# Batch 0 of hs goes to token order by SBUF transfers and 32x32 transposes on VectorE, in a Mamba-2 layer on one core

## The chip, the cores and the metric

The kernel runs on 1 core of a Trainium2 chip. The metric is the device time of one execution in microseconds (us); lower is better. Before the change it is 1607.4 us, the median of 3 runs (1606.33 to 1608.22).

## What is computed

A layer on two sequences of 512 tokens with 512 channels: LayerNorm, then x + mamba2(xn) + ffn(xn). The ffn is small. In the Mamba-2 part there are 128 heads of 64 channels, 8 groups with a state of 128, and chunks of 128 tokens. Cut to what the change touches:

```
proj = xn @ in_proj_w.T ; gate, hBC, dt = split(proj)
hBC = silu(depthwise_conv4(hBC) + conv_b) ; hs, B, C = split(hBC)
X = hs * dt                      # token order: a token is a row
Y_diag = (C B^T * L) X           # L: exp of differences of the decay sums
states = (B * decay_to_end)^T X  # per chunk, then carried over the chunks
Y_off  = C prev_states * exp(A_cs)
y = Y_diag + Y_off + D * hs      # here channels are rows
out = rmsnorm(y * silu(gate)) * norm_w @ out_proj_w.T
```

hs comes out of its projection and its convolution with channels on the partitions and tokens along them. X is needed with tokens on the partitions. So each tile of hs has to be turned.

## The kernel before, in words

Everything is float32; the large products are split in a high and a low part, so that one product is three matmuls (`mm3`, L58; `project`, L160: 12 matmuls of 128x512 for one batch of one tile). The kernel has three programs in a row: the front (L284 to L729: LayerNorm, ffn, dt and its sums, B and C), the loop over the 64 tiles of heads (L765 to L1057), and the back (L1103 to L1324: norm and output product). The change touches the loop; a tile is two heads, 128 channels, and each tile has two batches, b = 0 and 1. `u` in the semaphore counts is 2t + b.

The order on each engine is written out by hand, one list per engine, and the engines meet by semaphores. In iteration n of the loop:

- TensorE (PE, L862) projects hs of tile n for both batches (`fill(n, 0, b)`), makes the `states` of tile n-1 (L835, three matmuls for each batch), projects the gate of tile n-1 (`fill(n-1, 1, b)`), makes the `outputs` of tile n-1 (L843, 14 matmuls for each batch), and turns hs of tile n (`turn_hs`, L827: four 128x128 transposes for each batch, into a PSUM bank).
- VectorE (DVE, L1002): `skip` of tile n-2 (adds D * hs to the output bank, writes `yg`), `scale_hs` of tile n-1 (L949: xd = turned hs * dt, from PSUM), the three taps of the convolution of batch 0 (`conv`, L261), `mix`, `carry`, `mix`, `conv` of batch 1.
- ScalarE (ACT, L917): `drop` (eight short instructions that write the decay exponents of one batch), the first tap of the convolution (L253), `exps`, the split of weights (L154), `silu_hs` (L271) and `silu_gate` (L906).
- GpSimd (POOL, L1046): `decay` of tile n-1 (L1023: xw = xd * decay, needs `scale_hs`), `gating` of tile n-2 (L1040, needs `skip`), `scale_c` of tile n-1 (L1031), then the low part of weights (L158).
- SyncE (SP, L792) issues all transfers of the loop, on one queue: `cs_for` (rows for `drop`, 2 x 512 KB, after the drops of the tile before), `store` (2 x 256 KB, after `gating`), `growth` (2 x 384 KB, after `scale_c`), `load_pair` (weights, 512 KB). In iteration 62 it also loads 2 MB of output weights ahead of `growth` (L801), in iteration 63 the first rows of the back program (L804).

hs is kept twice (tiles of even and odd number); the banks of PSUM are 0 and 1 for hs, 2 and 3 for the gate, 4 and 5 for outputs, 6 and 7 for the turned hs and the states.

Of the kernel before, what the change touches and what calls it, by code (L numbers as in the profile page):

```python
# [26 lines left out]
P = 128  # L27
# [27 lines left out]
SQ = 32  # L55

# [8 lines left out]
def layer_kernel(nc, x, w_pairs, w_dt, params, dt_bias, a_log, norm_w, w_out,  # L65
# [6 lines left out]
    with ExitStack() as top:  # L72
# [48 lines left out]
        with ExitStack() as front:  # L121
# [76 lines left out]
            gate = sb("gate", [P, 2, BATCH, SEQ])  # L198
# [36 lines left out]
            names = ("tap0", "taps", "hs_ready", "gate_ready", "filled", "hs_turned", "xd_ready", "xw_ready",  # L235
# [28 lines left out]

            def conv(dve, t, q, b):

                u = t * 2 + b
                dve.wait_ge(s["tap0"], at("tap0", u))
                taps_rest(dve, hs[:, q % 2, b], hs_bank[:, b], par_of(t), s["taps"], at("taps", u - 1))
# [97 lines left out]
            def _(act):  # L367
# [126 lines left out]
                for b in range(BATCH):  # L494
                    act.wait_ge(s["filled"], at("filled", b))
                    tap_first(act, hs[:, 0, b], hs_bank[:, b], par_of(0), s["tap0"])
# [237 lines left out]
            with ExitStack() as three:  # L734
                sb, _ = alloc(three)
                xd = sb("xd", [P, BATCH, NC, P])
# [8 lines left out]
                y_bank = [bank[:, 4 + b].rearrange("p (c l) -> p c l", l=CH) for b in range(BATCH)]  # L745
# [20 lines left out]
                def _(sp):  # L766
# [15 lines left out]
                    def store(t, b):  # L782

                        sp.wait_ge(s["gated"], at("gated", t * 2 + b))
                        sp.dma_start(gated_dram[t, :, bass.ts(b, SEQ)], yg[:, b]).then_inc(gated_stored[b], 16)

                    for b in range(BATCH):
# [4 lines left out]
                    for n in range(1, TILES + 2):  # L792
# [19 lines left out]
                def _(pe):  # L812
# [14 lines left out]
                    def turn_hs(t, b):  # L827
# [5 lines left out]
                        last.then_inc(s["hs_turned"], 1)  # L833

                    def states(t, b):  # L835
                        u = t * 2 + b
                        after(pe, "xd_ready", u)
                        after(pe, "xw_ready", u)
                        for c in range(NC - 1):
# [20 lines left out]
                    for b in range(BATCH):  # L860
                        turn_hs(0, b)
                    for n in range(1, TILES + 1):  # L862
# [11 lines left out]
                        if n < TILES:  # L874
                            for b in range(BATCH):
                                turn_hs(n, b)

                @block.scalar
                def _(act):
# [20 lines left out]
                    def tap_next(t, b):  # L900
                        u = t * 2 + b
                        after(act, "filled", u)
                        after(act, "skip_added", u - 4)
                        tap_first(act, hs[:, t % 2, b], hs_bank[:, b], par_of(t), s["tap0"])
# [43 lines left out]
                def _(dve):  # L948
                    def scale_hs(t, b):  # L949
                        u = t * 2 + b  # L950
                        after(dve, "hs_turned", u)
# [431 lines left out]
```

## Time and profile before

| | |
|---|---|
| runs | 1607.4 us median (1606.33 to 1608.22) |
| profiled execution | 1606.28 us, span of its instructions 1604.6 us |
| PE busy | 1582.5 us, 99% of the span |
| PE weight load busy | 1340.7 us, 84% |
| ACT, DVE, POOL busy | 1195.6, 1166.5, 823.5 us |
| DMA queue of SP | 251.59 MB, 46.1% of 16 engines' span |
| granted TensorE clock, mean | 0.996 |
| front, loop, back | 0 to 183.6, 183.6 to about 1241, to 1604.6 us |

The first line counts whole executions. The profile is of one execution, whose own time is 1.1 us under the median. Busy times of matmuls overlap, since matmuls are pipelined: the distance between the starts of two matmuls is what a matmul costs PE. Rows of a timeline give the start in us from the span's start, the duration, the engine, the line and the operation with its output and inputs, how many neighbours are merged, and in brackets how long the engine idled ahead of it and what ended that. SPq rows are issues of transfers.

### The profile page before, as it was taken

What the parts mean: (1) busy time and instruction counts of PE and PEld (TensorE: products, weight loads), DVE (VectorE), ACT (ScalarE), POOL (GpSimd) and SP (SyncE); (2) the same over time, 40 slices, a digit from 0 to 9 for tenths busy, and PEclk for the clock granted to TensorE, in tenths of its full rate; (3) what the DMA queues carried; (4) which work ended last, traced back from release to release, by engine and by line L of the source; (5) the groups of instructions that cost most, each with busy time, mean ns of one, the idle gap of its engine ahead of it and who ended that gap; (6) DMA issues with size and microseconds to landing.
All of it is one profiled execution on the core that took longest, in us unless ns stands there. A gap on an engine that the chain in (4) does not pass through costs nothing. (4 is left out here: it accounts for less than half of the span.)

```text
span 1604.6 us, 28358 instructions
## 1 busy us (share of the span) xinstructions
PE 1582.5 (99%) x10364; PEld 1340.7 (84%) x10364; DVE 1166.5 (73%) x1991; ACT 1195.6 (75%) x2300; POOL 823.5 (51%) x506
## 2 busy tenths in 40 slices
PE   8999999999999999999999999999998999999999
PEld 7788888888888888888888888888886788888887
DVE  6877667677676767767676776767677888888874
ACT  4675688888888888888888888888888554454441
POOL 2243377676777767677776767777677000000000
PEclk9999999999999999999999999999999999999999
DMA  3022355545454554646455454545556843344411
GB/s 128 27 92 67 113 164 170 192 154 206 147 193 169 171 191 160 200 148 191 170 174 188 156 206 146 200 161 179 183 156 231 306 153 119 129 154 158 157 53 53
DMA packets 125897, 253.40 MB, mean 158 GB/s; under 512 B 8768, under 2 KB 44736, under 8 KB 123584
## 3 DMA queue, kind: packets, MB, share of 16 engines
q1 hardware_dynamic: 125760, 251.59, 46.1%
q8 instruction: 84, 1.38, 0.3%
q14 instruction: 53, 0.43, 0.1%
HBM read 212.76 MB, written 38.80 MB: 157 GB/s over the span
## 5 line engine op out<-in xcount | busy, mean ns | idle before, releaser
L60 PE MATMUL bank<-x_hi,w_hi 128*128 128x512 f32 x1152 | 462.5, 401 | 0.0
L62 PE MATMUL bank<-x_hi,w_lo 128*128 128x512 f32 x1152 | 449.8, 390 | 0.0
L61 PE MATMUL bank<-x_lo,w_hi 128*128 128x512 f32 x1152 | 448.8, 390 | 0.0
L261 DVE SCALAR_TENSOR_TENSOR hs<-bank,par,hs 128x511 f32<-128x511 f32 (+2 forms) x384 | 287.2, 748 | 175.2 <-ACT hs L253 166.2
L886 ACT ACTIVATE em<-rows,cs_tok 128x128 f32<-128x128 f32 x1024 | 311.8, 388 | 2.9 <-DMA rows<-cs_rows 2.9
L1036 POOL TENSOR_TENSOR cg<-grow,c_ch 128x768 f32<-128x768 f32 x128 | 295.3, 2325 | 2.8 <-DMA grow<-cs_grow 2.8
L158 POOL TENSOR_TENSOR w_lo<-w_raw,w_hi 128x1024 fp32r<-128x1024 f32 x73 | 224.0, 3069 | 105.3 <-ACT w_hi L154 105.3
L62 PEld LDWEIGHTS bank<-x_hi,w_lo 128*128 128x128 f32 x1152 | 216.5, 188 | 46.3
L61 PEld LDWEIGHTS bank<-x_lo,w_hi 128*128 128x128 f32 x1152 | 217.3, 189 | 40.8 <-issue 0.5
L60 PEld LDWEIGHTS bank<-x_hi,w_hi 128*128 128x128 f32 x1152 | 217.2, 188 | 40.5 <-issue 0.5
L1027 POOL TENSOR_TENSOR xw<-xd,to_end 128x384 f32<-128x384 f32 x128 | 103.8, 832 | 259.4 <-DVE xd L954 259.4
L963 DVE TENSOR_TENSOR em<-em,cb 128x1024 f32<-128x1024 f32 x128 | 187.7, 1467 | 1.1 <-ACT em L892 1.1
L253 ACT ACTIVATE hs<-bank,par 128x512 f32<-128x512 f32 x128 | 98.7, 771 | 113.8 <-PE bank L62 113.8
L1185 ACT ACTIVATE g_hi<-g_raw 128x1024 fp32r<-128x1024 f32 x62 | 65.7, 1060 | 156.5 <-PE out_bank L62 149.5
L852 PE MATMUL bank<-em,xd 128*64 128x128 f32 x2048 | 180.5, 276 | 1.8 <-POOL cg L1036 1.8
L986 DVE SCALAR_TENSOR_TENSOR yg<-hs,par,bank 128x512 f32<-128x512 f32 x128 | 95.3, 748 | 118.4 <-PE bank L856 72.3
L1044 POOL TENSOR_TENSOR yg<-yg,gate 128x512 f32<-128x512 f32 x128 | 164.8, 1308 | 1.6 <-DVE yg L986 1.6
L856 PE MATMUL bank<-cg,prev 128*64 128x128 f32 x1536 | 149.3, 273 | 0.0
L852 PEld LDWEIGHTS bank<-em,xd 128*64 128x64 f32 x2048 | 121.6, 137 | 24.6 <-issue 24.2
L892 ACT ACTIVATE em<-em 128x1024 f32<-128x1024 f32 x128 | 134.9, 1054 | 0.0
L977 DVE SCALAR_TENSOR_TENSOR prev<-prev,whole,bank 128x64 f32<-128x64 f32 x512 | 115.3, 278 | 17.3 <-ACT prev L898 12.0
L1278 DVE TENSOR_TENSOR g_lo<-g_raw,g_hi 128x1024 fp32r<-128x1024 f32 x62 | 75.9, 1225 | 52.9 <-ACT g_hi L1185 51.8
(177 smaller groups left out, 2642.8 us busy)
## 6 DMA issues: line engine op xcount, KB each, us to landing
rows<-cs_rows SPq DMA_DIRECT2D x128, 512.0 KB, 5.6
grow<-cs_grow SPq DMA_DIRECT2D x128, 384.0 KB, 7.1
w_raw<-w_pairs SPq DMA_DIRECT2D x73, 512.0 KB, 5.2
gated<-yg SPq DMA_DIRECT2D x128, 256.0 KB, 6.1
g_raw<-gated SPq DMA_DIRECT2D x15, 2048.0 KB, 8.4
cb<-w_out SPq DMA_DIRECT2D x16, 1024.0 KB, 5.1
cb<-x SPq DMA_DIRECT2D x4, 512.0 KB, 5.1
x_plus_ffn<-m_sb SPq DMA_DIRECT2D x8, 256.0 KB, 2.0
```

Source lines behind the costliest of these rows:

```text
L60: pe.matmul(out, a_hi, b_hi, start=first, stop=False)
L61: pe.matmul(out, a_hi, b_lo, start=False, stop=False)
L62: return pe.matmul(out, a_lo, b_hi, start=False, stop=last)
L158: pool.tensor_tensor(w_lo[:, slot], w_raw[:], w_hi[:, slot].bitcast(F32), ALU.subtract).then_inc(ring["lo"], 1)
L261: dve.scalar_tensor_tensor(dst[:, back:], bank[:, 0:SEQ - back], now[:, TAPS - 1 - back:TAPS - back], dst[:, back:], ALU.mult, ALU.add).th ...
L852: last = pe.matmul(y_bank[b][bass.ts(h, HD), c], xd[:, b, c, bass.ts(h, HD)], em[:, b, h, c], start=True, stop=c == 0)
L856: last = pe.matmul(y_bank[b][bass.ts(h, HD), c], prev[:, b, c - 1, bass.ts(h, HD)], cg[:, b, h, c - 1], start=False, stop=True)
L886: act.activation(em[:, b, h, c], rows[:, b, h, bass.ts(c, CH)], ACT.Relu, scale=-1.0, bias=cs_at(t, b, c, h)).then_inc(s[DROPS[b]], 1)
L892: act.activation(em[:, b], em[:, b], ACT.Exp, scale=-1.0).then_inc(s["exp_done"], 1)
L963: dve.tensor_tensor(em[:, b].rearrange("p h c l -> p h (c l)"), em[:, b].rearrange("p h c l -> p h (c l)"), cb[:, b, q:q + 1].rearrange("p ...
L1036: pool.tensor_tensor(cg[:, b].rearrange("p h c l -> p h (c l)"), grow[:, b], c_ch[:, t % G, b:b + 1].rearrange("p b c l -> p b (c l)").to_ ...
L1044: pool.tensor_tensor(yg[:, b], yg[:, b], gate[:, t % 2, b], ALU.mult).then_inc(s["gated"], 1)
```

## The change

Batch 0 of hs no longer goes through TensorE. ScalarE writes its Silu with the 32-token squares of each chunk apart (`by_square`), SP copies it within SBUF with four transfers (`spread`) into `hs_rows`, and VectorE transposes 32x32 squares of that into `xd` (`square_hs`) and then scales `xd` in place. The convolution of batch 0 runs in a buffer of its own (`hs_pre`), the outputs of batch 0 are laid in their bank by squares as well, and the gated result of batch 0 is put back into token order by GpSimd, in the `gate` buffer, from where it is stored. GpSimd's order changes: `gating` ahead of `decay`. Batch 1 goes as before.

```diff
@@ -262,16 +264,28 @@
+            in_order = lambda a: a.rearrange("p (c j s) -> p c j s", j=SQS, s=SQ)
+            by_square = lambda a: a.rearrange("p (j c s) -> p c j s", j=SQS, s=SQ)
+            by_block = lambda a: a.rearrange("p (j x) -> p j x", j=SQS)
...
             def silu_hs(act, t, par_t, b):
                 u = t * 2 + b
                 act.wait_ge(s["taps"], at("taps", u))
-                act.activation(hs[:, par_t, b], hs[:, par_t, b], ACT.Silu).then_inc(s["hs_ready"], 1)
+                if b:
+                    act.activation(hs[:, par_t, b], hs[:, par_t, b], ACT.Silu).then_inc(s["hs_ready"], 1)
+                else:
+                    after(act, "skip_added", u - 4)
+                    act.activation(by_square(hs[:, par_t, b]), in_order(hs_pre[:]), ACT.Silu).then_inc(s["hs_ready"], 1)
@@ -742,7 +757,8 @@
-                y_bank = [bank[:, 4 + b].rearrange("p (c l) -> p c l", l=CH) for b in range(BATCH)]
+                y_bank = [by_square(bank[:, 4]), bank[:, 5].rearrange("p (c l) -> p c l", l=CH)]
@@ -782,8 +798,17 @@
+                    def spread(t):
+
+                        after(sp, "hs_ready", 2 * t)
+                        if t:
+                            sp.wait_ge(hs0_turned, t)
+                        for j in range(SQS):
+                            sp.dma_start(hs_rows[bass.ts(j, SQ)], hs[:, t % 2, 0, bass.ts(j, NC * SQ)]).then_inc(hs_spread, 16)
+
+                    spread(0)
                     for b in range(BATCH):
                         cs_for(0, b)
@@ -805,6 +830,7 @@
                         if n < TILES:
                             for b in range(BATCH):
                                 growth(n, b)
+                            spread(n)
                         if n + 2 <= TILES:
                             load_pair(sp, G + n + 2)
@@ -857,8 +885,7 @@
-                    for b in range(BATCH):
-                        turn_hs(0, b)
+                    turn_hs(0, 1)
@@ -872,8 +899,7 @@
                         if n < TILES:
-                            for b in range(BATCH):
-                                turn_hs(n, b)
+                            turn_hs(n, 1)
@@ -900,13 +926,19 @@
...
                     def silu_gate(t, b):
                         u = t * 2 + b
                         act.wait_ge(gate_filled, u + 1)
-                        after(act, "gated", u - 4)
+                        if b:
+                            after(act, "gated", u - 4)
+                        elif t >= 2:
+                            act.wait_ge(gated_stored[b], (t - 1) * 16)
@@ -946,12 +978,23 @@
+                    def square_hs(t):
+                        u = t * 2
+                        dve.wait_ge(hs_spread, (t + 1) * SQS * 16)
+                        after(dve, "y_full", u - 2)
+                        after(dve, "xw_ready", u - 2)
+                        dve.transpose(xd[:, 0].rearrange("p c (q i) -> p i c q", q=SQ),
+                                      hs_rows[:].rearrange("p i (c s) -> p i c s", s=SQ)).then_inc(hs0_turned, 1)
+
                     def scale_hs(t, b):
...
-                        dve.tensor_tensor(by_head(xd[:, b]), by_head(turn_bank[b]),
+                        dve.tensor_tensor(by_head(xd[:, b]), by_head(turn_bank[b] if b else xd[:, b]),
                                           head(dt[:, NC * b:NC * (b + 1)], t).to_broadcast([P, NC, 2, HD]),
                                           ALU.mult).then_inc(s["xd_ready"], 1)
@@ -1003,6 +1049,7 @@
                             for b in range(BATCH):
                                 skip(n - 2, b)
+                        square_hs(n - 1)
                         for b in range(BATCH):
                             scale_hs(n - 1, b)
@@ -1041,14 +1088,18 @@
...
+                            pool.tensor_tensor(in_order(gate[:, t % 2, b]), by_square(yg[:, b]), in_order(gate[:, t % 2, b]),
+                                               ALU.mult).then_inc(s["gated"], 1)
 
                     for n in range(1, TILES + 1):
-                        for b in range(BATCH):
-                            decay(n - 1, b)
                         if n >= 2:
                             for b in range(BATCH):
                                 gating(n - 2, b)
+                        for b in range(BATCH):
+                            decay(n - 1, b)
```

`SQ` is 32 and `SQS` is 4. `states` of batch 0 gets the wait for `prev_steps` that `turn_hs` had.

On PE, from the outputs of batch 1 of one tile to the states of the next; between the two stand 24 matmuls of the projections, left out here by "...". Before:

```order
L852 MATMUL bank<-em,xd 64x128 x2
L856 MATMUL bank<-cg,prev 64x128 x2
L832 MATMUL bank<-ident,hs 128x128 [waits b3_prev_steps,b3_hs_ready]
L832 MATMUL bank<-ident,hs 128x128 x3
L832 MATMUL bank<-ident,hs 128x128 [waits b3_prev_steps,b3_hs_ready]
L832 MATMUL bank<-ident,hs 128x128 x3
...
L840 MATMUL bank<-xw,b_tok 128x128 [waits b3_xw_ready,b3_xd_ready]
```

Now, with the outputs of batch 0 written as four runs of 32 columns:

```order
L880 MATMUL bank<-em,xd 64x4x32 x2
L884 MATMUL bank<-cg,prev 64x4x32 x2
L880 MATMUL bank<-em,xd 64x128 [waits b3_grown,b3_skip_added,b3_prev_steps,b3_m_ready]
L880 MATMUL bank<-em,xd 64x128 x3
...
L858 MATMUL bank<-ident,hs 128x128 [waits b3_prev_steps,b3_hs_ready]
L858 MATMUL bank<-ident,hs 128x128 x3
...
L868 MATMUL bank<-xw,b_tok 128x128 [waits b3_prev_steps,b3_xw_ready,b3_xd_ready]
```

One group of four transposes of two is gone, and nothing took its place on PE. On DVE, from the last tap of one tile to the first tap of the next, before:

```order
L986 SCALAR_TENSOR_TENSOR yg<-hs,par,bank 128x512 [waits gated_stored0,b3_y_full]
L986 SCALAR_TENSOR_TENSOR yg<-hs,par,bank 128x512 [waits gated_stored1,b3_y_full]
L954 TENSOR_TENSOR xd<-bank,dt 128x512 [waits b3_xw_ready,b3_y_full,b3_hs_turned] x2
L261 SCALAR_TENSOR_TENSOR hs<-bank,par,hs 128x511 [waits b3_tap0]
```

Now:

```order
L1032 SCALAR_TENSOR_TENSOR yg<-hs,par,bank 128x512 [waits b3_gated,b3_y_full]
L1032 SCALAR_TENSOR_TENSOR yg<-hs,par,bank 128x512 [waits gated_stored1,b3_y_full]
L986 STREAM_TRANSPOSE xd<-hs_rows 128x4x128 [waits b3_xw_ready,b3_y_full,hs_spread]
L997 TENSOR_TENSOR xd<-xd,dt 128x512 [waits hs0_turned]
L997 TENSOR_TENSOR xd<-bank,dt 128x512 [waits b3_xw_ready,b3_y_full,hs1_turned]
L263 SCALAR_TENSOR_TENSOR hs_pre<-bank,par,hs_pre 128x511 [waits b3_tap0]
```

The transpose and its wait for the transfers stand ahead of both scalings and of the taps. On SP's queue, one iteration of the change:

```order
L796 DMA rows<-cs_rows 128x2x512 [waits b3_drops0]
L801 DMA gated<-gate 128x512 [waits b3_gated]
L801 DMA gated<-yg 128x512 [waits b3_gated]
L789 DMA grow<-cs_grow 128x2x384 [waits b3_grown] x2
L809 DMA hs_rows<-hs 32x4x128 [waits hs0_turned,b3_hs_ready]
L809 DMA hs_rows<-hs 32x4x128 x3
L150 DMA w_raw<-w_pairs 128x1024 [waits w_lo_done]
```

The four transfers stand behind `growth` and ahead of the weights; the other six issues are in the order they had.

## Rows read from the trace of the kernel before

**Rows 1.** the page: busy times, and SP's queue (packets, MB, share of 16 engines)

```profile
PE 1582.5 (99%) x10364; PEld 1340.7 (84%) x10364; DVE 1166.5 (73%) x1991; ACT 1195.6 (75%) x2300; POOL 823.5 (51%) x506
...
q1 hardware_dynamic: 125760, 251.59, 46.1%
```

**Rows 2.** timeline of PE over one iteration of the loop

```profile
614.22 1.09 PE L832 MATMUL bank<-ident,hs 128*128 128x128 f32 x8
615.07 0.47 PE L60 MATMUL bank<-x_hi,w_hi 128*128 128x512 f32 x1
...
620.63 1.50 PE L840 MATMUL bank<-xw,b_tok 128*128 128x128 f32 x12
621.89 0.48 PE L60 MATMUL bank<-x_hi,w_hi 128*128 128x512 f32 x1
...
630.72 0.99 PE L832 MATMUL bank<-ident,hs 128*128 128x128 f32 x7
```

**Rows 3.** timeline of DVE, same iteration

```profile
615.00 1.28 DVE L954 TENSOR_TENSOR xd<-bank,dt 128x512 f32<-128x512 f32 x2
618.92 2.32 DVE L261 SCALAR_TENSOR_TENSOR hs<-bank,par,hs 128x511 f32<-128x511 f32 x3 [2.63 <-ACT hs L253]
```

**Rows 4.** timeline of POOL, same iteration

```profile
615.77 1.62 POOL L1027 TENSOR_TENSOR xw<-xd,to_end 128x384 f32<-128x384 f32 x2 [3.92 <-DVE xd L954]
```

**Rows 5.** timeline of ACT, same iteration

```profile
609.86 0.63 ACT L274 ACTIVATE hs<-hs 128x512 f32<-128x512 f32 x1
...
611.86 0.63 ACT L274 ACTIVATE hs<-hs 128x512 f32<-128x512 f32 x1
...
618.10 0.78 ACT L253 ACTIVATE hs<-bank,par 128x512 f32<-128x512 f32 x1 [1.76 <-PE bank L62]
```

**Rows 6.** timeline of SP's issues, same iteration

```profile
606.61 0.94 SPq L785 DMA_DIRECT2D gated<-yg  x2
...
611.88 0.34 SPq L149 DMA_DIRECT2D w_raw<-w_pairs  x1
```

**Rows 7.** source line L773, `growth`, same iteration (durations in ns, starts, landing in us)

```profile
L773 SPq DMA_DIRECT2D grow<-cs_grow x2: 600/611/622, 607.6 to 608.4; - x2
...
DMA to landing us min/median/max: 7.4/7.5/7.6
```

**Rows 8.** source line L149, `load_pair`, same iteration

```profile
DMA to landing us min/median/max: 5.4/5.4/5.4
```

**Rows 9.** source line L773, 200 to 740 us

```profile
L773 SPq DMA_DIRECT2D grow<-cs_grow x65: 473/655/1289, 211.6 to 739.6; - x65
...
DMA to landing us min/median/max: 6.3/7.8/8.4
```

**Rows 10.** source line L773, 740 to 1200 us

```profile
L773 SPq DMA_DIRECT2D grow<-cs_grow x56: 488/656/1390, 739.6 to 1185.7; - x56
...
DMA to landing us min/median/max: 6.4/6.9/7.8
```

**Rows 11.** window in iteration 63: busy PE, PEld, DVE, ACT, POOL, clock, DMA, GB/s

```profile
1225.00:1226.00 1.00, 1.00 (x10) 0.96 (x9) 1.00 (x2) 1.00 (x5) 0.00 (x0) 1.00 1.21 292
```

**Rows 12.** source line L1218, the transposes of the back program

```profile
L1218 DVE STREAM_TRANSPOSE g_turn<-g_red x16: 711/711/714, 1256.5 to 1583.1; 128x512 f32<-128x512 f32 x16
```

**Rows 13.** source line L773 in iteration 62, behind the output weights

```profile
L773 SPq DMA_DIRECT2D grow<-cs_grow x2: 569/631/693, 1203.2 to 1203.9; - x2
...
DMA to landing us min/median/max: 10.6/10.7/10.9
```

**Rows 14.** timeline of PE in iteration 62 to 63

```profile
1208.22 1.09 PE L832 MATMUL bank<-ident,hs 128*128 128x128 f32 x8
```

**Rows 15.** timeline of ACT at the loop's start

```profile
187.96 2.45 ACT L886 ACTIVATE em<-rows,cs_tok 128x128 f32<-128x128 f32 x8 [2.87 <-DMA rows<-cs_rows]
...
200.60 0.63 ACT L274 ACTIVATE hs<-hs 128x512 f32<-128x512 f32 x1 [0.42 <-DVE hs L261]
```

**Rows 16.** timeline of PE, same stretch

```profile
201.72 1.09 PE L832 MATMUL bank<-ident,hs 128*128 128x128 f32 x8
```

More of the change, by code:

```diff
@@ L55 @@
 SQ = 32
+SQS = CH // SQ
 def mm3(pe, out, a_hi, a_lo, b_hi, b_lo, first, last):
@@ L197, in layer_kernel @@
             hs = sb("hs", [P, 2, BATCH, SEQ])
-            gate = sb("gate", [P, 2, BATCH, SEQ])
+            hs_pre = sb("hs_pre", [P, SEQ])
+            hs_rows = sb("hs_rows", [P, P // SQ, NC * SQ])
             two = ExitStack()
@@ L234, in layer_kernel @@
             hs_bank, gate_bank = bank[:, 0:2], bank[:, 2:4]
-            names = ("tap0", "taps", "hs_ready", "gate_ready", "filled", "hs_turned", "xd_ready", "xw_ready",
+            names = ("tap0", "taps", "hs_ready", "gate_ready", "filled", "xd_ready", "xw_ready",
                      "drops0", "drops1", "exp_done", "m_ready", "states_full", "prev0", "prev_steps", "grown", "y_full",
@@ L268, in conv @@
                 dve.wait_ge(s["tap0"], at("tap0", u))
-                taps_rest(dve, hs[:, q % 2, b], hs_bank[:, b], par_of(t), s["taps"], at("taps", u - 1))
+                taps_rest(dve, hs_raw(q % 2, b), hs_bank[:, b], par_of(t), s["taps"], at("taps", u - 1))
             def silu_hs(act, t, par_t, b):
@@ L832, in turn_hs @@
                             last = pe.transpose(turn_bank[b][:, c], hs[:, t % 2, b, bass.ts(c, CH)], ident[:])
-                        last.then_inc(s["hs_turned"], 1)
+                        last.then_inc(hs1_turned, 1)
                     def states(t, b):
@@ L838, in states @@
                         after(pe, "xw_ready", u)
+                        if b == 0:
+                            after(pe, "prev_steps", u - 2)
                         for c in range(NC - 1):
@@ L902, in tap_next @@
                         after(act, "filled", u)
-                        after(act, "skip_added", u - 4)
-                        tap_first(act, hs[:, t % 2, b], hs_bank[:, b], par_of(t), s["tap0"])
+                        if b:
+                            after(act, "skip_added", u - 4)
+                        else:
+                            after(act, "hs_ready", u - 2)
+                        tap_first(act, hs_raw(t % 2, b), hs_bank[:, b], par_of(t), s["tap0"])
                     def silu_gate(t, b):
@@ L948, in _ @@
                 def _(dve):
+                    def square_hs(t):
[5 more added lines that the diff above has]
+                                      hs_rows[:].rearrange("p i (c s) -> p i c s", s=SQ)).then_inc(hs0_turned, 1)
                     def scale_hs(t, b):
                         u = t * 2 + b
-                        after(dve, "hs_turned", u)
-                        after(dve, "y_full", u - 2)
-                        after(dve, "xw_ready", u - 2)
-                        dve.tensor_tensor(by_head(xd[:, b]), by_head(turn_bank[b]),
+                        if b == 0:
+                            dve.wait_ge(hs0_turned, t + 1)
+                        else:
+                            dve.wait_ge(hs1_turned, t + 1)
+                            after(dve, "y_full", u - 2)
+                            after(dve, "xw_ready", u - 2)
+                        dve.tensor_tensor(by_head(xd[:, b]), by_head(turn_bank[b] if b else xd[:, b]),
                                           head(dt[:, NC * b:NC * (b + 1)], t).to_broadcast([P, NC, 2, HD]),
@@ L983, in skip @@
                         after(dve, "y_full", u)
-                        if t:
+                        if b == 0:
+                            after(dve, "gated", u - 2)
+                        elif t:
                             dve.wait_ge(gated_stored[b], t * 16)
-                        dve.scalar_tensor_tensor(yg[:, b], hs[:, t % 2, b],
+                        flat = (lambda a: a) if b else by_block
+                        dve.scalar_tensor_tensor(flat(yg[:, b]), flat(hs[:, t % 2, b]),
                                                  par[:, t, W_D:W_D + 1],
-                                                 y_bank[b].rearrange("p c l -> p (c l)"),
+                                                 flat(bank[:, 4 + b]),
                                                  ALU.mult, ALU.add).then_inc(s["skip_added"], 1)
```

13 lines of the change are left out of this document (10 added, 3 removed).

## The prediction

> **What bounds the kernel now.** I read the page first, to see which engine never rests: PE is busy for 99% of the span [rows 1]. Then the timeline of PE over one iteration of the loop: from the first transpose at 614.22 to that of the next tile at 630.72 is 16.50 us, and the rows follow each other without a gap [rows 2]. The other engines rest once in each iteration and wait for PE or for each other: DVE 2.63 us ahead of the taps, POOL 3.92 us ahead of `decay`, ACT 1.76 us ahead of the first tap [rows 3 to 5]. So in the loop an iteration lasts as long as PE's own work, and work taken from PE is worth its full price as long as what replaces it arrives in time. Last I read the transfers, since the replacement goes through SP's queue, which is far from idle: 46.1% of the span [rows 1], and all of it in one burst in each iteration.
>
> **What PE is relieved of.** Eight transposes take PE from 614.22 to 615.07, 0.85 us, or 0.107 each [rows 2]. Four go: 0.43 us in an iteration. Nothing is added on PE. Its 14 output matmuls of batch 0 write four runs of 32 columns in place of one of 128; no row has such a write, and I take it as free (bounds below, with the rivals).
>
> **What replaces them, and by when.** Take the start of the transposes as the mark (614.22 in the iteration shown). The new chain for batch 0 is: Silu, four transfers, a transpose on DVE, scaling, `decay` on POOL, `states` on PE.
>
> When is it due? PE reaches the states 5.56 us after the first projection (620.63 less 615.07) [rows 2]; with four transposes in front that is mark + 0.43 + 5.56 = mark + 5.99. Back from there: the two decays take 1.62 [rows 4]; POOL starts them 0.77 after the first scaling starts (615.77 less 615.00) [rows 3, 4]; the DVE transpose takes 0.71 by the contiguous ones of the back program [rows 12]. That is 3.10 from landing to the last decay. The states of batch 1 come half of 1.26 us behind those of batch 0 [rows 2], which gives 0.63 back. With a little for the wake-up I take 2.5. **The four transfers have to land by mark + 3.5.**
>
> When do they land? The Silu of batch 0 ends at 610.49, mark - 3.7 [rows 5], so SP can issue early. But it issues behind `growth`, and the queue is full. The second `growth` is issued at 608.4, mark - 5.8, and lands 7.5 us later [rows 7]. Over the loop there are two stretches: until 740 us the median landing is 7.8 us, worst 8.4 (65 issues); after it 6.9 (56 issues) [rows 9, 10]. So `growth` lands at mark + 2.0 in about 32 iterations (worst 2.6), and at mark + 1.1 in about 28.
>
> The transfers behind it are 256 KB. Lower end: the weights, 512 KB, are issued at 611.88 and land after 5.4, at 617.3, 1.3 us behind `growth` [rows 6, 8]; half the bytes is 0.65. Upper end: if the queue's time goes by packets, 125760 packets in 46.1% of 16 engines' span are 94 ns each on an engine [rows 1], and 512 packets of 512 B on 16 engines are 3.0 us. The nearest row is a window in which the loads of L804, also in pieces of 512 B, land: 292 GB/s [rows 11], so 0.9 us. I take 0.9. Landing is then at mark + 2.9 in the early stretch, + 3.5 at worst, and + 2.0 in the late one: just in time.
>
> The Trainium skill says in "SBUF — State Buffer", section "Door 1: The DMA port swizzle (why `[64,N]` ≈ `[32,N]`)", that a transfer over 32 partitions reaches 8 of the 16 ports and tends to about 218 GB/s; each of these four writes 32 partitions. By that an estimate is 1.2 us, landing at mark + 3.2 early in the loop, up to 0.3 too late in its worst tiles, and a sum of about 1587. The trace of before has no transfer over 32 partitions to hold against it.
>
> **Other costs.** The DVE transpose writes floats 16 bytes apart. No row shows that: lower end 0.71, upper end twice that, 1.42; I take 0.71, as the operation reads and writes the same number of elements [rows 12]. At 1.42 the deadline is mark + 2.8, and the early stretch is 0.1 late. DVE gets 0.71 us more in each iteration and stands waiting for the transfers, with the taps of batch 0 queued behind; scaling ends at landing + 2.0, mark + 4.9, where the taps began at mark + 4.7 and would now begin at + 4.3 [rows 3]. The taps slip by 0.6. Who waits for them: the second Silu on ACT (611.86) [rows 5], needed by PE 2.4 us later at 614.22; and ACT's rest of 1.76 shrinks by 0.43 and 0.6, and stays positive. The gating of POOL runs in what was its rest of 3.92 [rows 4]; if it is half as slow again in its new order of 32-token pieces, it is still done before xd comes. ACT's Silu in squares and the longer wait of SP ahead of the weights (0.47 us for each issue by the stores [rows 6], 1.9 in all; the weights are needed 12 us later) cost nothing for the same reason.
>
> **Two places where the cover is gone.** In iteration 62 the 2 MB of output weights stand ahead of `growth`: its issue at 1203.9 lands 10.7 later, at 1214.6, and the transfers 0.9 behind that, at 1215.5 [rows 13]. The mark there is 1208.22 [rows 14] and the deadline 1211.7: PE stands still for 3.8 us. In iteration 63 the wait just before has shifted the mark, so I take nothing. At the start of the loop `spread(0)` stands ahead of the first rows: four issues, 1.9 us, for which ACT was already waiting 2.87 us [rows 15]. ACT's chain from 187.96 to the end of the second Silu at 201.23 moves to 203.1, where PE would want it at 201.72 [rows 16]. Transposes for batch 1 then end at 203.5 in place of 202.6 for both: 1.0 us lost, the first two savings included.
>
> **Sum.** 62 iterations x 0.43 = 26.7 saved; less 3.8, less 1.0: 21.9 us. The profiled execution took 1606.3, so 1584.4; it lies 1.1 under the median of the runs, so against the median 1607.4 - 21.9 = 1585.5. I say 1585, with 1578 (both costs absent) to 1590 for this case alone.
>
> **Rivals.** (1) The transfers are late in every iteration: the wait for them takes the place of PE's transposes. With a cost c for the four, the early stretch is late by 2.0 + c - 3.5, the late one by 1.1 + c - 3.5. Up to c = 1.5 nothing is lost; at c = 2.2 about 32 x 0.7 = 22 us, all of the gain; at the upper end, 3.0, 32 x 1.5 + 28 x 0.6 = 65, and the kernel is slower: 1585 + 65 = 1650. The point from which it decides is 2.2 us. For it speaks that the burst fills the queue and that these are the smallest packets in the loop; against it the 292 GB/s of [rows 11] and that nothing in the four touches HBM. A slow DVE transpose moves the same limit by up to 0.7. I give 0.15 to a partial loss (1590 to 1604), 0.11 to more.
>
> (2) The output matmuls of batch 0 are slowed by their runs of 32. Lower end nothing. Upper end, twice as long, 14 x 0.107 = 1.5 us in each of 64 tiles, 96 us: 1681. It outweighs the gain from 24 ns for each matmul. Nothing in the rows shows one slowed in this way, and every run is still 32 long. The Trainium skill, same page and section, holds that "any non-contiguous PSUM access pattern significantly slows down matmuls"; by that rule this rival is the one that comes true. The runs here break only three times in a matmul, so: 0.05.
>
> (3) The change frees PE but another engine holds the iteration at 16.5 us: ACT rests least, 1.76 us [rows 5]. Its Silu of batch 0 (0.63 us) would have to become three times as long. Near 1608; 0.04, and 0.03 more for losses and gains that happen to cancel.
>
> **How the numbers follow.** The forecast has 0.62. A measurement of this kernel can tell about 0.2%, 3.2 us, from no change. Faster: 0.62 + 0.15 = 0.77. Same: 0.07. Slower: 0.11 + 0.05 = 0.16. The range reaches from 1578 to 1608, over the partial losses and the case of no change, and leaves out the 0.16 and a little at the low end.
>
> **What would show it.** Right: the distance from one group of transposes to the next is 16.07 us; the transfers land 0.9 us behind `growth`; PE shows no idle time ahead of the states but once, near 1200 us, of some 4 us; POOL's first decay starts near mark + 4.5. Wrong: PE idle in most iterations with the releaser POOL xw (rival 1), or output matmuls of batch 0 starting more than 0.107 us apart (rival 2), or DVE's transposes well over 0.71. The forecast falls if the four transfers cost more than 1.5 us behind `growth`.

## The result: 1655.6 us, slower by 3.0%

| | before | after |
|---|---|---|
| runs, median | 1606.9 us (1605.6 to 1608.2) | 1655.6 us (1652.4 to 1657.9) |
| ratio | | 1.0303 [1.029, 1.0316] |
| profiled execution, span | 1606.3, 1604.6 us | 1656.2, 1654.5 us |
| granted TensorE clock, mean | 0.996 | 0.994 |

The forecast of 1585 us missed, with the wrong sign and outside its range. The clock is not the main cause. On the page after the change PE has less to do and is less busy; SP's queue carries more and smaller packets:

```profile
PE 1571.3 (95%) x10108; PEld 1314.2 (79%) x10108; DVE 1345.2 (81%) x2055; ACT 1187.7 (72%) x2300; POOL 774.9 (47%) x506
...
q1 hardware_dynamic: 162624, 268.39, 51.8%
...
L1006 DVE TENSOR_TENSOR em<-em,cb 128x1024 f32<-128x1024 f32 x128 | 302.4, 2362 | 0.3 <-ACT em L918 0.3
...
L986 DVE STREAM_TRANSPOSE xd<-hs_rows 128x512 f32<-128x512 f32 x64 | 70.7, 1104 | 119.0 <-DMA hs_rows<-hs 118.9
```

The third row holds the surprise: `mix` (em = em * cb), an instruction that the change doesn't touch. It took this before, from the groups by line:

```profile
L963 DVE TENSOR_TENSOR em<-em,cb 128x1024 f32<-128x1024 f32 x128 | 187.7, 1467 | 1.1 <-ACT em L892 1.1
```

0.9 us more in each of 128, 115 us of DVE's time. The waits of PE over the whole span (total, times, longest) say where that reaches PE:

```profile
PE bank L858 <- ACT hs L285: 50.6, 46, 1.1
PE bank L868 <- DVE xd L997: 10.7, 12, 3.6
```

PE waits at its transposes for the Silu of batch 1, which the prediction had in time. It does not wait for POOL's xw, the releaser that rival 1 named. In the 60 distances from one group of transposes to the next, between 204.9 and 1237.1 us, 16 are 16.05 to 16.07 us, just the forecast; 15 are 17.13 to 17.20; 29 are longer, up to 18.8. Their sum is 68.6 us over 60 x 16.06. That is the miss: 1584.4 + 68.6 = 1653.0 of the 1656.2 profiled. By the starts of PE's rows some 54 us of it are lost at the transposes and 14 at the states. The granted clock is 1.00 over these 60.

**A disturbed iteration beside a good one.** DVE after, timeline (start, duration); 604 to 614 is disturbed, 621 to 629 is the good one behind it:

```profile
599.05 1.11 DVE L986 STREAM_TRANSPOSE xd<-hs_rows 128x512 f32<-128x512 f32 x1 [0.53 <-DMA hs_rows<-hs]
...
604.66 2.75 DVE L1006 TENSOR_TENSOR em<-em,cb 128x1024 f32<-128x1024 f32 x1
607.34 1.86 DVE L1020 SCALAR_TENSOR_TENSOR prev<-prev,whole,bank 128x64 f32<-128x64 f32 x8
609.12 3.01 DVE L1006 TENSOR_TENSOR em<-em,cb 128x1024 f32<-128x1024 f32 x1
612.05 2.30 DVE L263 SCALAR_TENSOR_TENSOR hs<-bank,par,hs 128x511 f32<-128x511 f32 x3
...
621.81 1.45 DVE L1006 TENSOR_TENSOR em<-em,cb 128x1024 f32<-128x1024 f32 x1
...
625.49 1.22 DVE L1006 TENSOR_TENSOR em<-em,cb 128x1024 f32<-128x1024 f32 x1
```

POOL after, the same stretch:

```profile
602.70 3.63 POOL L1083 TENSOR_TENSOR cg<-grow,c_ch 128x768 f32<-128x768 f32 x2
608.64 2.40 POOL L159 TENSOR_TENSOR w_lo<-w_raw,w_hi 128x1024 fp32r<-128x1024 f32 x1 [2.32 <-ACT w_hi L155]
...
620.34 4.63 POOL L1083 TENSOR_TENSOR cg<-grow,c_ch 128x768 f32<-128x768 f32 x2
625.80 3.16 POOL L159 TENSOR_TENSOR w_lo<-w_raw,w_hi 128x1024 fp32r<-128x1024 f32 x1 [0.83 <-ACT w_hi L155]
```

ACT's Silu of batch 1 and PE's transposes behind it (615.07 disturbed, 631.12 good):

```profile
614.39 0.63 ACT L285 ACTIVATE hs<-hs 128x512 f32<-128x512 f32 x1 [2.90 <-DVE hs L263]
```

```profile
615.07 0.66 PE L858 MATMUL bank<-ident,hs 128*128 128x128 f32 x4 [1.03 <-ACT hs L285]
...
631.12 0.66 PE L858 MATMUL bank<-ident,hs 128*128 128x128 f32 x4
```

Put the two engines side by side. In the disturbed iteration the second of the two cg starts near 604.5, just ahead of the mix at 604.66. The second cg ends at 602.70 + 3.63 = 606.33, and the mix at 604.66 + 2.75 = 607.41: 1.1 us behind, about its own length. The second mix starts at 609.12 with w_lo under way since 608.64. w_lo ends at 611.04, and the mix again 1.1 us behind. In the good one the first mix, at 621.81, meets only the end of the first cg and is ahead of the second (near 622.2). The second mix is ahead of w_lo, 625.49 to 625.80: the mix takes 1.22, and w_lo 3.16 in place of 2.40. So of a mix and a GpSimd instruction one waits until the other has ended, and the one that starts first wins. Before the change both mixes were early enough, from the timelines of DVE and of POOL:

```profile
604.65 2.03 DVE L963 TENSOR_TENSOR em<-em,cb 128x1024 f32<-128x1024 f32 x1
...
608.38 1.22 DVE L963 TENSOR_TENSOR em<-em,cb 128x1024 f32<-128x1024 f32 x1
```

```profile
603.78 4.61 POOL L1036 TENSOR_TENSOR cg<-grow,c_ch 128x768 f32<-128x768 f32 x2
608.62 3.23 POOL L158 TENSOR_TENSOR w_lo<-w_raw,w_hi 128x1024 fp32r<-128x1024 f32 x1 [0.23 <-ACT w_hi L154]
```

The first mix waited for the rest of the first cg (2.03 us) and was ahead of the second cg; the second mix was ahead of w_lo by 0.24 us. The Trainium skill states this in "SBUF — State Buffer", section "Who interferes with whom": "A DVE instruction with two SBUF inputs contends with a GpSimd instruction that reads SBUF", the pair of ports that they share is an exclusive lock, and the order of issue decides who blocks. The traces agree: 1.22 alone, 3.01 behind w_lo.

**A second kind of disturbed iteration.** In the one above the transfers were early: DVE's transpose starts at 599.05, 1.1 us behind the mark of 597.93 (the start of PE's transposes, as in the prediction). More often they are late, and the mix is blocked all the same. DVE and POOL in the iteration with its mark at 631.12:

```profile
634.23 1.09 DVE L986 STREAM_TRANSPOSE xd<-hs_rows 128x512 f32<-128x512 f32 x1 [2.24 <-DMA hs_rows<-hs]
...
638.79 1.83 DVE L1006 TENSOR_TENSOR em<-em,cb 128x1024 f32<-128x1024 f32 x1
...
642.32 3.44 DVE L1006 TENSOR_TENSOR em<-em,cb 128x1024 f32<-128x1024 f32 x1
```

```profile
637.71 4.62 POOL L1083 TENSOR_TENSOR cg<-grow,c_ch 128x768 f32<-128x768 f32 x2
642.29 2.40 POOL L159 TENSOR_TENSOR w_lo<-w_raw,w_hi 128x1024 fp32r<-128x1024 f32 x1
```

The transpose waits for the transfers until 3.11 us behind the mark. The first mix is ahead of the second cg. The second mix is late, and w_lo, which starts as soon as the second cg ends, is 0.03 us ahead of it. Sorted by the start of DVE's transpose, the 60 iterations fall into three groups without an overlap:

| transpose starts behind the mark | iterations | second mix against w_lo | it takes | lost on PE |
|---|---|---|---|---|
| 0.5 to 1.4 us (first mix behind the second cg) | 13 | 0.47 to 0.62 us behind | 2.85 to 3.02 us | 14 us |
| 1.7 to 2.6 us | 16 | from 0.32 ahead to 0.02 behind | 1.22 us | none |
| 2.7 to 4.3 us | 31 | 0.02 to 0.04 us behind | 3.43 to 3.46 us | 55 us |

So transfers that land early disturb an iteration as well as late ones; only a window of 1 us is good.

Why it reaches PE: mix, mix and the taps of batch 1 stand in a row on DVE, and the Silu behind the taps. From one Silu of batch 1 (597.24) to the next (614.39) are 17.15 us, with no work of PE in between: Silu, table, eight drops, first tap on ACT; taps, mix, carry, mix, taps on DVE. It is longer than PE's 16.07. In the late kind the row of DVE starts at the transfers instead, and PE loses up to 1.3 us at the Silu and the rest at the states.

### The profile page after: what moved, and what is told of

The parts are those of the page before. It is cut to its first block and busy times, and to the rows that moved or that the text cites. A ratio compares the mean times of both kernels' runs of the same rounds, so it can differ in the third digit from the quotient of the medians.

```text
span 1654.5 us, 28229 instructions
## 1 busy us (share of the span) xinstructions
PE 1571.3 (95%) x10108; PEld 1314.2 (79%) x10108; DVE 1345.2 (81%) x2055; ACT 1187.7 (72%) x2300; POOL 774.9 (47%) x506
## 5 line engine op out<-in xcount | busy, mean ns | idle before, releaser
L1006 DVE TENSOR_TENSOR em<-em,cb 128x1024 f32<-128x1024 f32 x128 | 302.4, 2362 | 0.3 <-ACT em L918 0.3
L1083 POOL TENSOR_TENSOR cg<-grow,c_ch 128x768 f32<-128x768 f32 x128 | 281.3, 2219 | 2.3 <-DMA grow<-cs_grow 2.3
L159 POOL TENSOR_TENSOR w_lo<-w_raw,w_hi 128x1024 fp32r<-128x1024 f32 x73 | 189.6, 2598 | 110.0 <-ACT w_hi L155 109.8
L1094 POOL TENSOR_TENSOR gate<-yg,gate 128x512 f32<-128x512 f32 x64 | 82.2, 1284 | 214.6 <-DVE yg L1032 214.6
L986 DVE STREAM_TRANSPOSE xd<-hs_rows 128x512 f32<-128x512 f32 x64 | 70.7, 1104 | 119.0 <-DMA hs_rows<-hs 118.9
L263 DVE SCALAR_TENSOR_TENSOR hs_pre<-bank,par,hs_pre 128x511 f32<-128x511 f32 (+2 forms) x192 | 143.4, 747 | 23.1 <-ACT hs_pre L255 18.2
L263 DVE SCALAR_TENSOR_TENSOR hs<-bank,par,hs 128x511 f32<-128x511 f32 (+2 forms) x192 | 143.0, 745 | 5.0 <-ACT hs L255 0.4
L285 ACT ACTIVATE hs<-hs 128x512 f32<-128x512 f32 x64 | 40.3, 630 | 145.3 <-DVE hs L263 145.3
```

What stands on the lines that cost most here:

```text
L159: pool.tensor_tensor(w_lo[:, slot], w_raw[:], w_hi[:, slot].bitcast(F32), ALU.subtract).then_inc(ring["lo"], 1)
L263: dve.scalar_tensor_tensor(dst[:, back:], bank[:, 0:SEQ - back], now[:, TAPS - 1 - back:TAPS - back], dst[:, back:], ALU.mult, ALU.add).th ...
L1006: dve.tensor_tensor(em[:, b].rearrange("p h c l -> p h (c l)"), em[:, b].rearrange("p h c l -> p h (c l)"), cb[:, b, q:q + 1].rearrange("p ...
L1083: pool.tensor_tensor(cg[:, b].rearrange("p h c l -> p h (c l)"), grow[:, b], c_ch[:, t % G, b:b + 1].rearrange("p b c l -> p b (c l)").to_ ...
```

## The experiments

All ratios are against the kernel before, run in the same job. I began with four edits, and three theories: (L) the transfers land late, "A" in the expectations; (O) GpSimd's new order; (M) the mixes blocked by GpSimd, "B" in the expectations. From run 5 on these also have a theory C, that DVE simply has too much work.

**1. The old order of GpSimd in the changed kernel** (decay, then gating).

```diff
                     for n in range(1, TILES + 1):
+                        for b in range(BATCH):
+                            decay(n - 1, b)
                         if n >= 2:
...
-                        for b in range(BATCH):
-                            decay(n - 1, b)
```

> The change with GpSimd's old order (decay ahead of gating) put back. Theory A (landing): the wait for the four transfers behind growth stretches the iterations, whatever GpSimd's order is: 1650 to 1665 us. Theory B (contention): VectorE is late and its two mixes then start behind GpSimd instructions and wait for them (mean of a mix 2.36 us after the change, 1.47 before), so what GpSimd does at that moment matters: decay no longer waits behind gating, scale_c starts 2.6 us later, and the mean of a mix changes by over 0.2 us, the time by over 10 us in either direction.

1684.3 us, ratio 1.0479 [1.0459, 1.0499]: worse than the change. PE's wait has moved:

```profile
PE bank L868 <- DVE xd L997: 49.3, 44, 4.9
```

The mix is down to 1.81 us in the mean, but `gating` and `scale_c` now wait for the transfers as well, and with them the stores and `growth`, behind which the next transfers queue. That ring is my reading of the order of the queue; the wait for xd is what is shown. The new order is needed once the transfers are there.

**2. The new order alone**, in the kernel before (`gating` ahead of `decay`).

> The kernel before with only GpSimd's new order (gating ahead of decay). TensorE sets the iteration there, and gating falls into GpSimd's rest of 3.9 us. Both theories: 1604 to 1609 us, no change that can be told; the first mix may get shorter than its 1.6 to 2.0 us, since scale_c is over earlier.

1605.3 us, 0.9991 [0.9982, 1.0]; mix 1.46 us. The order alone costs nothing: decay is not late there, the second cg starts 1.3 us ahead of the first mix and is nearly over when it comes.

**3. The transfers ahead of `growth`** on SP's queue.

```diff
                         if n < TILES:
+                            spread(n)
                             for b in range(BATCH):
                                 growth(n, b)
-                            spread(n)
```

> The change with the four transfers issued ahead of growth on SP's queue. They then land at about 614.5 to 615 in the clock of the iteration shown, before VectorE comes to them; growth lands some 2.5 us later, still ahead of scale_c. Theories A and B both: VectorE is not late, the mixes fall back to 1.2 to 1.7 us, iterations of 16.05 us throughout, 1580 to 1590 us. If a third cause is at work (the transpose of 1.10 us, VectorE's load as such), it stays above 1620 us.

1649.0 us, 1.0249 [1.021, 1.0288], where both theories had 1580 to 1590. Nearly all of DVE's wait for the transfers is gone, and 42 us of 49 stay. The mix takes 2.75 us in the mean, and PE waits at 57 turns for the Silu, between 200 and 1240 us:

```profile
PE bank L858 <- ACT hs L285: 58.2, 57, 1.1
```

Nearly every iteration is now of the 17.15 kind. The transfers are early: in 56 of 60 iterations the transpose starts 0.5 to 1.2 us behind the mark and the first mix 0.15 to 0.24 us behind the second cg.

**4. No transfers but the first four.** Tiles 1 to 63 take hs of batch 0 from the rows of tile 0; the copy is what is left out.

> The change with the four transfers only in tile 0; in later tiles VectorE transposes the squares of tile 0 again (the output is then made from the wrong hs for batch 0) and waits for nothing. Theory A: all iterations 16.05 us, 1578 to 1588 us. Theory B: the same, if the slip of VectorE by the transpose and the longer scaling alone (1.1 us) does not make the mixes late; if it does, 1600 to 1640 us.

1646.9 us, 1.0247 [1.0231, 1.0262]. From 300 to 1000 us:

```profile
L1005 DVE TENSOR_TENSOR em<-em,cb 128x1024 f32<-128x1024 f32 x82 | 236.4, 2884 | 0.0
...
L857 PE MATMUL bank<-ident,hs 128*128 128x128 f32 x164 | 27.0, 287 | 42.0 <-ACT hs L285 42.0
```

No transfer can be late here, and PE waits 42.0 us at 41 turns for the Silu. All 60 iterations are of the early kind, with the transpose 0.5 us behind the mark. Theory L alone has fallen.

**5. GpSimd's low split cut to one column** of each group (the low part of the weights is not made, so that part of the products is wrong).

```diff
-                            split_lo(pool, n + 1 + G, (n + 1) % 2)
+                            low_cut(n + 1 + G, (n + 1) % 2)
```

> The change with GpSimd's low part of the weights cut to one column of each 128 in the loop (the projections of tiles 1 to 63 lack most of their low part). The landing of the transfers and the first mix stay as they are. Theory A (landing): 1640 to 1660 us. Theory B (contention): the second mix no longer starts behind a 2.4 us instruction of GpSimd and takes 1.22 us in place of 3.0; the loop of ACT and DVE, 17.15 us in the disturbed iterations, gets 1.8 shorter and falls under TensorE's 16.05: 1585 to 1605 us. Theory C (VectorE simply has too much work since the transpose takes 1.10 and not 0.71 us): no more than 0.3 us in an iteration, above 1630 us.

1610.3 us, 1.003 [1.0019, 1.0041]; mix 1.56 us. Taking away one instruction that DVE does not depend on gives back 45 us. Theory M stands, though the time is 5 us above the range that it had; PE's waits for the Silu are one of 1.1 us, and what is left is 14.7 us for xd. Late iterations (34 here) cost 0.7 us each, where they cost 1.8 with the whole w_lo: as an estimate, that puts 1.1 of the 1.8 down to the blocked mix and the rest to the late transfers.

**6. The taps of batch 1 ahead of the second mix**, with the whole computation in place.

```diff
-                        mix(n - 1, 1)
                         if n < TILES:
                             conv(dve, n, n, 1)
+                        mix(n - 1, 1)
```

> The change with the taps of batch 1 ahead of the second mix on VectorE. No work is left out. Theory B: the Silu of batch 1 no longer stands behind a mix that waits for GpSimd, and the second mix starts when GpSimd's split of weights is over; the ACT and DVE loop loses 3 us, and only the landing of the transfers can still bound: 1585 to 1610 us. Theory A: the landing still sets it, 1640 to 1660 us. If the second mix comes too late for the outputs of batch 1, TensorE waits for em by VectorE.

1613.9 us, 1.0051 [1.0033, 1.007]. The Silu no longer stands behind the second mix; no wait for it is left. What is left on PE is 17.1 us for xd, and DVE waits 137.7 us for the transfers:

```profile
PE bank L868 <- DVE xd L997: 17.1, 16, 5.3
```

**7. Both: the swap, and the transfers ahead of `growth`.**

> The swap of the run before it and the four transfers ahead of growth. Theory B with what is left of theory A taken away: all iterations 16.05 us, 1578 to 1592 us, the fastest of all. Theory A alone would give what the transfers ahead of growth gave without the swap, 1649 us.

1587.5 us, 0.9881 [0.9862, 0.9901]: the time that was forecast for the change. Most distances between turns are 16.05 to 16.08. The contention is still there, from DVE's timeline:

```profile
599.69 2.66 DVE L1006 TENSOR_TENSOR em<-em,cb 128x1024 f32<-128x1024 f32 x1
602.27 1.86 DVE L1020 SCALAR_TENSOR_TENSOR prev<-prev,whole,bank 128x64 f32<-128x64 f32 x8
604.05 2.31 DVE L263 SCALAR_TENSOR_TENSOR hs<-bank,par,hs 128x511 f32<-128x511 f32 x3
606.27 1.22 DVE L1006 TENSOR_TENSOR em<-em,cb 128x1024 f32<-128x1024 f32 x1
```

The first mix still waits for cg; w_lo runs from 603.67 to 606.08, beside taps that read PSUM and one tile of SBUF, and neither is slowed (2.41 and 2.31 us). The second mix comes behind it. Distance 62 to 63 is 20.45, 4.4 us more than 16.07. PE waits 2.4 us of it for xd, and behind the wait, from 1198 to 1202 us, the granted clock is 0.58.

**8. The transposes written side by side** instead of 16 bytes apart, in the changed kernel (channels of batch 0 in a wrong order).

> The change with VectorE's transpose writing its squares side by side (wrong order of channels in xd of batch 0). It measures the price of writing 16 bytes apart: 0.71 us as in the back program in place of 1.10. Theory C: 0.4 us less in each disturbed iteration, 1625 to 1640 us. Theory B: VectorE is 0.4 us earlier, which helps fully only where it tips a mix ahead of the GpSimd instruction; the first mix waits 0.3 to 0.4 us less or more as decay is earlier as well: 1620 to 1660 us.

1640.8 us, 1.0217 [1.02, 1.0235]. Rows of the transpose, min, median and max:

```profile
L986 DVE STREAM_TRANSPOSE xd<-hs_rows x64: 702/711/716, 187.7 to 1264.1; 128x512 f32<-128x512 f32 x64
```

So the spread write costs 0.39 us of the 1.10. The kernel gets 15 us back; the mix stays at 2.26 us, and the kernel slow. 21 of the 60 iterations are good in place of 16, and the latest good start of the transpose moves from 2.6 to 2.9 us behind the mark.

**9. The swap alone**, in the kernel before.

> The kernel before with only the swap on VectorE (taps of batch 1 ahead of the second mix). TensorE sets the iteration there: 1604 to 1609 us, no change. If part of the gain of 19 us of the swapped version came from the swap itself, this is under 1600 us.

1608.8 us, 1.001 [1.0, 1.0019]. PE is full there; the swap cures only what the change brings.

**10. Lateness alone**: the kernel before, with 1.8 us of idle work on DVE ahead of the scalings.

```diff
+                        idle_work()
                         for b in range(BATCH):
                             scale_hs(n - 1, b)
```

> The kernel before with idle work on VectorE ahead of the scalings, at the place of the new transpose: one transpose with writes 16 bytes apart (1.10 us) and one product of two SBUF tiles (0.7 us). Nothing of the change is in it: no transfers, TensorE's transposes all there, GpSimd's old order. Theory B says that lateness of VectorE alone tips the mixes behind GpSimd: the mean of a mix rises from 1.47 to over 2 us and the iteration from 16.5 to some 17 us, 1620 to 1660 us. Theory A: nothing to wait for, VectorE has 4.6 us of rest in an iteration, 1605 to 1612 us.

1608.0 us, 1.0005 [0.9996, 1.0015]. My theory that DVE's lateness by itself is enough fell. The mixes take 1.35 and 2.29 us. With `gating` between `decay` and `scale_c`, cg starts late too, at 605.11, behind the first mix (604.88); the second mix waits for the second cg, not for w_lo, and the Silu is still in time.

**11. The best version with the old order of GpSimd.**

> The swapped version with the transfers ahead of growth, with GpSimd's old order (decay ahead of gating). If the new order is needed: gating stands between decay and scale_c, scale_c ends 2.6 us later, the first mix waits for gating or scale_c, and outputs wait for em or cg: 1595 to 1630 us. If not: 1585 to 1590 us.

1620.8 us, 1.0084 [1.0069, 1.0099]; PE waits 22.9 us for the mixes, ahead of its outputs. The new order is worth 33 us in this version.

**12. The two seams as well**: the first four transfers behind the first rows, and the loads of the output weights behind everything else in their iteration.

```diff
-                    spread(0)
                     for b in range(BATCH):
                         cs_for(0, b)
+                    spread(0)
...
+                        if n < TILES:
+                            spread(n)
...
+                        if n + 2 <= TILES:
+                            load_pair(sp, G + n + 2)
                         if n - 2 == TILES - BODY + HALF:
```

> The swapped version with the transfers ahead of growth; the transfers of tile 0 behind the first rows, and the loads of the output weights and of the first rows of the back program behind everything else of their iteration. The waits of 2.4 and 1.3 us of TensorE near the loop's end should go, and 1 us at its start: 1581 to 1586 us against 1587.5.

1583.2 us, 0.9851 [0.9835, 0.9867]: faster than both kernels, by 24 and 72 us. Its interval just meets that of run 7. The seam at the end is cured: distance 62 to 63 is 16.08. For the one at the start that is not shown; PE waits 4.4 us there for the first xw.

**13. Lateness and the new order together**, with no transfer: run 10 with run 2's edit.

> The kernel before with two edits together: GpSimd gates ahead of the decays (0.9991 alone) and VectorE does 1.8 us of idle work ahead of the scalings (1.0005 alone). No transfer, no transpose by VectorE. Theory of the conjunction: a late VectorE and a scale_c that stands right behind the decay are needed together. Then the first mix finds the scale_c of batch 1 under way and the second finds w_lo under way, they take some 2.75 and 3.0 us, the loop between ScalarE and VectorE of about 17.15 us sets the iteration, and the time is 1640 to 1660 us. Rival (the transfers themselves are needed as well): the mixes stay near the 1.4 and 2.3 us of the idle work alone, and the time stays within 1605 to 1615 us.

1615.0 us, 1.0049 [1.0034, 1.0064]: at the edge of the rival's range, far from the 1640 of the conjunction, and slower than either edit alone. The trace shows the pair that was expected, DVE and POOL:

```profile
605.91 2.91 DVE L969 TENSOR_TENSOR em<-em,cb 128x1024 f32<-128x1024 f32 x1
608.75 1.86 DVE L983 SCALAR_TENSOR_TENSOR prev<-prev,whole,bank 128x64 f32<-128x64 f32 x8
610.52 2.85 DVE L969 TENSOR_TENSOR em<-em,cb 128x1024 f32<-128x1024 f32 x1
```

```profile
604.11 3.64 POOL L1043 TENSOR_TENSOR cg<-grow,c_ch 128x768 f32<-128x768 f32 x2
609.89 2.40 POOL L158 TENSOR_TENSOR w_lo<-w_raw,w_hi 128x1024 fp32r<-128x1024 f32 x1 [2.15 <-ACT w_hi L154]
```

but it lengthens only 20 of 62 iterations, to 16.9 us where the others are 16.50: 8 us. Both are needed to bring it and no transfer is; but in this kernel it does not hold from one iteration to the next, as it does in run 4. Behind each of the 20 disturbed ones cg starts 6.2 us behind the mark in place of 5.1, and the first mix is 0.4 us ahead of the second cg again. PE's four more transposes lie ahead of those that wait for this Silu and cover 0.43 us of it. Whether that is why it heals was not tried.

**14. Run 6 with contiguous transposes** (channels of batch 0 in a wrong order).

> The change with the taps of batch 1 ahead of the second mix (1613.9 us), and the 32x32 transposes written side by side, so that the channels of batch 0 come in a wrong order: that is the part of the computation that is altered. The transpose falls from 1.10 to 0.71 us. If what is left above 1585 us is the landing of the transfers and xd of batch 0 behind it, 0.4 us in nearly every iteration comes back in part: 1592 to 1608 us. If what is left is held by something else (the queue of growth alone), the time stays at 1610 to 1616 us.

1606.7 us, 1.0 [0.9991, 1.001]: of the 26 us between runs 6 and 7 the spread write holds 8; run 7 gets all of them back with the spread write in place, by the transfers' place in the queue.

## Why the prediction was wrong, step by step

- **What bounds, and the 0.43 us for each iteration:** right. Where no wait falls in, iterations are 16.05 to 16.08 us, in the change and in run 7. Outputs written in runs of 32 columns cost nothing; rival 2 is out, and the rule of the Trainium skill that the prediction quotes for it does not hold for these writes.
- **Landing 0.9 us behind `growth`:** right for the transfers issued in the disturbed iteration shown first, too low over the loop. From the landings by source line there, `growth` first, then the transfers:

```profile
L789 SPq DMA_DIRECT2D grow<-cs_grow x2: 593/622/652, 607.6 to 608.3; - x2
...
DMA to landing us min/median/max: 6.7/7.1/7.6
```

```profile
L809 SPq DMA_DIRECT2D hs_rows<-hs x4: 553/604/609, 610.5 to 612.4; - x4
...
DMA to landing us min/median/max: 4.1/4.4/4.7
```

  608.3 + 7.6 = 615.9, and 612.4 + 4.4 = 616.8, so 0.9. Over the loop it is 0.8 to 2.4, with a median of 1.2. The Trainium skill's 218 GB/s ("SBUF — State Buffer", "Door 1") gave 1.2 as an estimate, and the median agrees with it.
- **The deadline of mark + 3.5:** right in form for the states, and 0.6 too wide. They lose nothing while the transpose starts up to 2.9 us behind the mark; at 652.39, which is 3.68 behind the mark of 648.71, they lose 0.8. Of the 0.6 the transpose is 0.4: it was taken as 0.71, with 1.42 as upper end, and it is 1.10 (run 8 shows the cause). The Trainium skill says in the same section, of SBUF's lines of 16 bytes, that each access which crosses to a new one pays; the trace agrees, 0.39 us for 512 elements. But the states are not what fails first: the second mix is blocked from 2.7 us behind the mark on, and that deadline is in no term. "Just in time" left nothing over, and runs 6 and 7 price it: 26 us, once the swap is in.
- **The step that failed: "The taps slip by 0.6", and ACT's rest "stays positive".** The slip was priced by who waits for it, with every duration on the way kept at its value of before. Two durations were not constants. The second mix was short because it started 0.24 us ahead of w_lo; w_lo waits for ACT or for the end of the second cg, and is ahead of a second mix that comes late. And GpSimd's new order was costed at nothing, since its rest covers it [rows 4]; but it also moves `scale_c` from behind 2.5 us of gating to right behind `decay`, ahead of the first mix in place of beside it. The two mixes of the iteration shown first take 5.76 us where they took 3.25: 2.5 more, against a rest of 1.76 on ACT [rows 5]; in the late kind they take 5.27, on top of a slip of up to 2.1 us. Run 4 shows it with no transfer in play, at 17.15 us in each iteration. Taken back one at a time the swap is worth 41 us, the transfers' place 7, both 68: either delay hides behind the other.
- **Rival 1** named the wait for POOL's xw. PE's time went to the Silu (50.6 us), and to xd for 10.7. The late transfers that it starts from are real, and start the 31 iterations that hold 55 of the 68.6 us. But they reach PE by a way that it does not have, and with its c at 1.2 in the median it forecasts no loss at all. That its upper end of 1650, for c = 3.0, lies near the measured time is luck.
- **The seams:** at the output weights PE waits 3.6 us for xd, close to the 3.8 forecast, but the distance there is 22.56, 6.5 more than 16.06. Behind the wait the granted clock (the third number from the end of each row) is 0.50, its lower level, 1.2 GHz; for that the sum has no term. Windows before and behind the end of the wait (busy us of PE, PEld, DVE, ACT, POOL, then clock, DMA share, GB/s):

```profile
1261.00:1264.00 3.00, 0.00 (x1) 0.03 (x1) 2.80 (x4) 1.68 (x5) 0.94 (x2) 0.79 0.32 114
1264.00:1267.00 3.00, 3.00 (x13) 3.00 (x14) 2.93 (x4) 0.35 (x2) 3.00 (x3) 0.50 0.82 234
```

  At the start ACT waits 6.02 us for the rows, 3.15 more than in [rows 15], where 1.9 was forecast; the turn is at 204.86, so its end lies at 205.3 where the forecast had 203.5.
- **A slip in the range:** with both costs absent the sum gives 1607.4 - 26.7 = 1580.7, not the 1578 that is named.

Not settled: what moves the landing of the transfers against the mark, by nearly 4 us from one iteration to another; and why run 13 heals after each disturbed iteration.

## What to carry to other kernels

When a change delays one of DVE and GpSimd, list the DVE instructions with two SBUF inputs and what GpSimd runs beside each, with the gap between their starts; where it is smaller than the slip, price the mix at its length plus what is left of the other's instruction. Look at both sides: an earlier start can move a GpSimd instruction ahead of the mix just as a later one can move the mix behind it. Follow the delayed chain round the ring, ACT included, and compare it with the bound engine's iteration. The cure here was not to remove the collision but to take the critical chain off it: what feeds the bound engine goes ahead of what may be blocked. And a transfer that is due "just in time" behind a long one belongs ahead of it, if the long one has slack.

## What the runs showed of the hardware

- A mix of 128x1024 floats takes 1.22 us alone, and 3.44 when it starts just behind a GpSimd instruction that reads SBUF, as at 642.32, 0.03 us behind w_lo; GpSimd's low split takes 2.40 alone, 3.16 behind a mix. The direction turns on hundredths of a us in the starts: in the 60 iterations of the change the second mix is free up to 0.02 us behind w_lo, and blocked from 0.02 on.
- DVE's transpose of 32x32 squares over 128x512 floats: 0.71 us written contiguously, 1.10 us written 16 bytes apart.
- Matmuls of 128 columns that write PSUM in four runs of 32 are not slowed: iterations of 16.05 us with 14 of them, 0.43 us shorter than before, which is the four transposes.
- Four transfers within SBUF of 64 KB over 32 partitions take 0.60 us each to issue. They land 4.1 to 4.7 us after issue behind `growth` in the iteration shown first, and in run 12, ahead of it, in a median of 2.6:

```profile
DMA to landing us min/median/max: 2.2/2.6/3.9
```
